# 8-head attention: output selection and one over the denominators multiplied into the values as each two heads leave PSUM

### What does this kernel compute?

```python
ms = _topk_mask(ss, K)
md = _topk_mask(sd, K)
ss_g = ss * ms
sd_g = sd * md
q = jnp.einsum('bthed,bthe->bhtd', q5, sd_g)
k = jnp.einsum('bthed,bthe->bhtd', k5, ss_g)
v = jnp.einsum('bthed,bthe->bhtd', v5, ss_g)
attn = jax.nn.softmax(jnp.einsum('bhid,bhjd->bhij', q * scale, k), axis=-1)
out = jnp.einsum('bhij,bhjd->bihd', attn, v)
o5 = jnp.einsum('bthd,dm->bthm', out, Wo).reshape(b, t, H, E, DIM)
return jnp.einsum('bthem,bthe->btm', o5, md)
```

### What does the change do?

The selection `md` is multiplied by one over the denominators into a small tile `zgate`, for two heads and both tiles at a time; two multiplies, one for each tile, write the values of these two heads from PSUM into all five experts' places of `zg`, two buffers that lie in memory shared with other stages. `ho` and `copies_z` go. GpSimd folds `zg` after its sums of the next batch's projections. In the last batch GpSimd adds the second and third pair of heads to the first as they arrive, and VectorE adds the last pair and makes `z` of both tiles.

```diff
...
@@ -189,9 +189,9 @@
               (0, (I, M_ROWS), F32), (I * M_ROWS, (W0,), F32), (I * M_ROWS + W0, (2, W0), F32), (I * M_ROWS + 3 * W0, (3, W0), BF16),
               *((HALVES_AT + k * NT * P // 2, (NT, P), F16) for k in range(4)))
 
-        m.xnT, m.cT, m.vx, m.ho, m.aoT, m.xdTh, m.xdTl = share("work0", 3 * NT * P + NT * NH0,
+        m.xnT, m.cT, m.vx, zg0, m.aoT, m.xdTh, m.xdTl = share("work0", 3 * NT * P + NT * NH0,
               (0, (NT, P), F32), (NT * P, (NT, P), F32), (2 * NT * P, (NT, NH0, DH0 + 1), F32),
-              (0, (I, HD1), F32), (0, (I, HP2, P), F32),
+              (0, (E1, H1, DH1), F32), (0, (I, HP2, P), F32),
               (2 * NT * P, (NT, P), F16), (2 * NT * P + NT * P // 2, (NT, P), F16))
 
         m.xt = sb("xt", [P, NT, D])
@@ -243,10 +243,12 @@
         m.xT32 = sb("xT32", [P, I, P])
         m.n2 = sb("n2", [P, I, D])
 
-        m.q2h = sb("q2h", [P, 4, S], F16)
-        m.q2l = sb("q2l", [P, 4, S], F16)
-        m.k2h = sb("k2h", [P, 2, 2 * S], F16)
-        m.k2l = sb("k2l", [P, 2, 2 * S], F16)
+        m.q2h, m.q2l, m.k2h, m.k2l, m.weT, zg1 = share("late", 4 * 512 + NT * P,
+              (0, (4, S), F16), (512, (4, S), F16), (1024, (2, 2 * S), F16), (1536, (2, 2 * S), F16), (2048, (NT, P), F32),
+              (0, (E1, H1, DH1), F32))
+        m.weT = m.weT[0:E3]
+        m.zg = (zg0, zg1)
+        m.zgate = sb("zgate", [P, I, 2, E1])
         m.nmax = sb("nmax", [P, 2, I, 2], BF16)
 
         m.lg = sb("lg", [P, NT, E3])
@@ -534,8 +538,8 @@
 
 
             def turn_z(b, i):
-                if isinstance(b, int) and i == 1:
-                    pe.wait_ge(s.z_last, 1)
+                if isinstance(b, int):
+                    pe.wait_ge(s.z_last, i + 1)
                 else:
                     pe.wait_ge(s.z_sum, b * I + (i + 1))
                 for c in range(3):
@@ -751,29 +755,48 @@
                 for c in chunks3[1]:
                     gate_products(b + 1, c, SUMS + b * GROUPS + c // E1)
                 if h >= 5 and h % 2 == 1:
-                    o = (h - 5) // 2
-                    dve.wait_ge(s.O_ready, b * H1 + (2 * o + 2 + RING))
-                    O = bank_O[o % 2][:, 0:4 * (DH1 + 1)].rearrange("p (h i c) -> p h i c", h=2, i=I)
-                    den = m.den[:, 4 * (o % 2):4 * (o % 2) + 4]
-                    ch.link(dve.reciprocal(den.rearrange("p (h i) -> p h i", h=2), O[:, :, :, DH1]))
-                    dst = m.ho[:, :, 2 * o * DH1:(2 * o + 2) * DH1].rearrange("p i (h c) -> p h i c", h=2)
-                    for hh in range(2):
-                        ins = dve.tensor_tensor(dst[:, hh, :, :], O[:, hh, :, 0:DH1], wide(den[:, 2 * hh:2 * hh + 2], DH1), ALU.mult)
-                    ins.then_inc(s.O_free, 1)
+                    values_gated(b, (h - 5) // 2, more)
                 for c in chunks3[2]:
                     gate_products(b + 1, c, SUMS + b * GROUPS + c // E1)
                 if more:
                     for k in turns_of(h):
                         split_qk(b + 1, k)
 
-            def copies_z(b, i, z_group):
-                if i == 0:
-                    dve.wait_ge(s.O_free, b * O1 + (O1 + RING))
-                dve.wait_ge(s.prod_free, z_group - 1)
-                md = m.topm[:, b * I + i, G1:2 * G1].rearrange("p (h e) -> p h e", h=H1)
-                for e in range(E1):
-                    ins = dve.tensor_tensor(heads8(m.prod[:, i, e, :]), heads8(m.ho[:, i, :]), wide(md[:, :, e], DH1), ALU.mult)
-                ins.then_inc(s.z_ready, 1)
+            def values_gated(b, o, more):
+                dve.wait_ge(s.O_ready, b * H1 + (2 * o + 2 + RING))
+                O = bank_O[o % 2][:, 0:4 * (DH1 + 1)].rearrange("p (h i c) -> p h i c", h=2, i=I)
+                den = m.den[:, 4 * (o % 2):4 * (o % 2) + 4].rearrange("p (h i) -> p h i", h=2)
+                ch.link(dve.reciprocal(den, O[:, :, :, DH1]))
+                of_batch = m.topm[:, :, :].rearrange("p (b i) g -> p b i g", b=B)[:, b, :, :]
+                md = of_batch[:, :, G1 + 2 * o * E1:G1 + 2 * (o + 1) * E1].rearrange("p i (h e) -> p i h e", h=2)
+                share_of = den.rearrange("p h i -> p i h").unsqueeze(3).to_broadcast([P, I, 2, E1])
+                ch.link(dve.tensor_tensor(m.zgate[:, :, :, :], md, share_of, ALU.mult))
+                if o == 0:
+                    dve.wait_ge(s.z_free, b * I + I)
+                for i in range(I):
+                    dst = m.zg[i][:, :, 2 * o:2 * o + 2, :]
+                    val = O[:, :, i, 0:DH1].unsqueeze(1).to_broadcast([P, E1, 2, DH1])
+                    g = m.zgate[:, i, :, :].rearrange("p h e -> p e h").unsqueeze(3).to_broadcast([P, E1, 2, DH1])
+                    ins = dve.tensor_tensor(dst, val, g, ALU.mult)
+                    if o == H1 // 2 - 1:
+                        ins.then_inc(s.z_ready, 1)
+                        if not more:
+                            sum_last(b, i)
+                if o == H1 // 2 - 1:
+                    dve.wait_ge(s.z_ready, b * I + I)
+                    dve.sem_inc(s.O_free, 1)
+                else:
+                    ins.then_inc(s.O_free, 1)
+                    if not more:
+                        dve.wait_ge(s.O_free, b * O1 + (o + 1 + RING))
+                        dve.sem_inc(s.z_pair, 1)
+
+            def sum_last(b, i):
+                dve.wait_ge(s.z_ready, b * I + i + 1)
+                dve.wait_ge(s.z_fold, I)
+                t = m.zg[i]
+                ch.link(dve.tensor_tensor(t[:, :, 0:2, :], t[:, :, 0:2, :], t[:, :, 6:8, :], ALU.add))
+                dve.tensor_tensor(m.z[:, i, :].rearrange("p (e c) -> p e c", e=E1), t[:, :, 0, :], t[:, :, 1, :], ALU.add).then_inc(s.z_last, 1)
 
             def add_x2(b, i):
                 dve.wait_ge(s.wo_ready, b * I + (i + 1 + 1))
@@ -796,12 +820,8 @@
                 ch.loop(b, DVE_STEPS_B)
                 for h in range(HEAD_STEPS, STEPS):
                     step(b, h, True)
-                z_group = SUMS + b * GROUPS + SUMS
-                copies_z(b, 0, z_group)
                 for h in range(HEAD_STEPS):
                     step(b + 1, h, False)
-                    if h == 0:
-                        copies_z(b, 1, z_group + 1)
                     if h == 1:
                         split_v(b + 1)
                     if h == 4:
@@ -816,15 +836,6 @@
                     latent_norm(dve, early, k - 1)
                 if r == 0 and k < 2:
                     latent_stats(dve, stats, early, k)
-            z_group = SUMS + (B - 1) * GROUPS
-            for i in range(I):
-                copies_z(B - 1, i, z_group + i)
-
-            dve.wait_ge(s.z_ready, B * I)
-            t = m.prod[:, 1, :, :].rearrange("p e (h c) -> p e h c", h=H1)
-            ch.link(dve.tensor_tensor(t[:, :, 0:4, :], t[:, :, 0:4, :], t[:, :, 4:8, :], ALU.add))
-            ch.link(dve.tensor_tensor(t[:, :, 0:2, :], t[:, :, 0:2, :], t[:, :, 2:4, :], ALU.add))
-            dve.tensor_tensor(m.z[:, 1, :].rearrange("p (e c) -> p e c", e=E1), t[:, :, 0, :], t[:, :, 1, :], ALU.add).then_inc(s.z_last, 1)
             for b in early:
                 latent_split(dve, b, bank_S[b % 2])
             for i in range(I):
@@ -858,18 +869,27 @@
                 if more:
                     for k in range(SUMS):
                         sums(b + 1, k)
+                    for i in range(I):
+                        pool.wait_ge(s.z_ready, b * I + (i + 1))
+                        t = m.zg[i]
+                        ch.link(pool.tensor_tensor(t[:, :, 0:4, :], t[:, :, 0:4, :], t[:, :, 4:8, :], ALU.add))
+                        ch.link(pool.tensor_tensor(t[:, :, 0:2, :], t[:, :, 0:2, :], t[:, :, 2:4, :], ALU.add))
+                        pool.tensor_tensor(m.z[:, i, :].rearrange("p (e c) -> p e c", e=E1), t[:, :, 0, :], t[:, :, 1, :], ALU.add).then_inc(s.z_sum, 1)
+                        pool.wait_ge(s.z_sum, b * I + (i + 1))
+                        pool.sem_inc(s.z_free, 1)
                 else:
                     for k in range(2):
                         latent_rstd(k)
+                        pool.wait_ge(s.z_pair, k + 2)
+                        for i in range(I):
+                            t, at = m.zg[i], 2 * (k + 1)
+                            ins = pool.tensor_tensor(t[:, :, 0:2, :], t[:, :, 0:2, :], t[:, :, at:at + 2, :], ALU.add)
+                            if k == 0:
+                                ch.link(ins)
+                            else:
+                                ins.then_inc(s.z_fold, 1)
+                    for k in range(2):
                         split(N_W1 + 2 + k)
-                for i in range(I if more else 1):
-                    pool.wait_ge(s.z_ready, b * I + (i + 1))
-                    t = m.prod[:, i, :, :].rearrange("p e (h c) -> p e h c", h=H1)
-                    ch.link(pool.tensor_tensor(t[:, :, 0:4, :], t[:, :, 0:4, :], t[:, :, 4:8, :], ALU.add))
```

(13 more changed lines are left out.)

### Where does the old version spend its time?

One profiled execution on the slowest core, in us unless ns is written; L12 is line 12 of the kernel. 1 busy time (PEld: TensorE's weight loads), 2 busy tenths in 40 slices (PEclk: granted clock), 3 DMA queues, 4 the chain that ended last, 5 costly groups with the idle time before them and its releaser, 6 DMA issues.

```text
span 761.9 us, 15577 instructions
## 1 busy us (share of the span) xinstructions
PE 610.9 (80%) x5721; PEld 387.8 (51%) x5721; DVE 569.0 (75%) x1043; ACT 324.3 (43%) x565; POOL 417.5 (55%) x349
## 2 busy tenths in 40 slices
PE   6399756798468658838428899999999998799997
PEld 5277522354244335325313456666666665566766
DVE  4837899659969985995976777667667766489887
ACT  2433200231132132113213787767858766455661
POOL 5424254417636652769593756656656666346652
PEclk9999977769779858965556999999999999989999
DMA  7311100000000000003310000000000000000001
GB/s 190 90 34 29 55 1 0 0 2 1 0 2 0 0 0 0 0 0 97 96 28 0 2 2 2 2 2 2 2 2 2 2 2 2 1 1 0 0 0 28
DMA packets 14163, 12.95 MB, mean 17 GB/s; under 512 B 3120, under 2 KB 11936, under 8 KB 14112
## 3 DMA queue, kind: packets, MB, share of 16 engines
q1 hardware_dynamic: 14112, 12.25, 5.6%
HBM read 11.72 MB, written 0.52 MB: 16 GB/s over the span
## 4 chain that ended last, share of the span: by engine, by line
PE 57%; DVE 28%; issue 7%; ACT 3%; POOL 3%; DVEq 1%; DMA 1%; ACTq 0%; SPq 0%; POOLq 0%; PEld 0%
DVE work L717 5%; PE banks L1034 5%; PE banks L1712 5%; DVE work L775 4%; PE banks L1041 4%; PE banks L950 3%; PE banks L465 3%; PE banks L1059 3%; PE banks L1019 2%; PE banks L952 2%; PE banks L951 2%; PE banks L1067 2%; PE banks L1422 2%; PE banks L1061 2%; PE banks L1060 2%
## 5 line engine op out<-in xcount | busy, mean ns | idle before, releaser
L1361 POOL TENSOR_TENSOR attn<-work,attn 128x512 f16<-128x512 f32 (+1 forms) x96 | 141.9, 1481 | 94.8 <-ACT attn L1160 94.8
L1250 DVE TENSOR_REDUCE nmax<-banks 128x2 bf16<-128x1024 f32 x64 | 78.3, 1223 | 21.5 <-PE banks L1019 21.3
L717 DVE TENSOR_TENSOR work<-banks,gatev 128x512 f32<-128x512 f32 x120 | 79.3, 684 | 15.8 <-PE banks L467 15.3
L465 PE MATMUL banks<-weights,xbTh 128*128 128x512 f16 x120 | 50.7, 422 | 28.2 <-DVE work L717 26.7
L1469 POOL TENSOR_SCALAR work<-work 128x512 f16<-128x512 f32 x64 | 53.0, 851 | 35.7 <-ACT work L1401 33.1
L1159 ACT ACTIVATE work<-banks,maskbias 128x512 f32<-128x512 f32 x64 | 44.3, 692 | 59.7 <-PE banks L1041 59.7
L845 POOL TENSOR_TENSOR work<-work 128x512 f32<-128x512 f32 x24 | 30.5, 1269 | 66.6 <-DVE work L717 64.6
L1407 DVE TENSOR_TENSOR work<-work 128x512 f16<-128x512 f32 x64 | 57.1, 949 | 12.2 <-POOL work L1469 12.2
L1712 PE MATMUL banks<-ident,work 128*128 128x128 f32 x276 | 53.3, 331 | 8.5 <-DVE work L1912 3.0
L490 PE MATMUL banks<-attn 64*128 64x256 f16 x64 | 22.1, 360 | 47.0 <-ACT work L631 37.9
L1059 PEld LDWEIGHTS banks<-work,attn 128*128 128x128 f16 x512 | 46.8, 97 | 18.8 <-POOL attn L1361 10.8
(11 more groups left out here) (275 smaller groups left out, 1922.2 us busy)
## 6 DMA issues: line engine op xcount, KB each, us to landing
stage<-in_L_ffn_w SPq DMA_DIRECT2D x8, 512.0 KB, 3.9
stage<-in_L_ffn_Wkv SPq DMA_DIRECT2D x4, 640.0 KB, 3.9
stage<-in_L_ffn_Wq SPq DMA_DIRECT2D x2, 640.0 KB, 5.1
xt<-in_x SPq DMA_DIRECT2D x1, 512.0 KB, 4.2
ct<-in_ctx SPq DMA_DIRECT2D x1, 512.0 KB, 5.5
wo<-in_L_xattn_Wo SPq DMA_DIRECT2D x1, 512.0 KB
stage<-in_L_xattn_Wv SPq DMA_DIRECT2D x1, 512.0 KB, 3.7
stage<-in_L_xattn_Wq SPq DMA_DIRECT2D x1, 512.0 KB, 3.5
```

Of the source, the lines that this page charges most:

```text
L465: pe.matmul(o, xh, wh, start=True, stop=False)
L717: dve.tensor_tensor(heads8(m.prod[:, k, e, :]), heads8(bank_pj[c % 2][:, :]), wide(g, DH1), ALU.mult).then_inc(s.prod_ready, 1)
L1250: dve.tensor_reduce(m.nmax[:, p % 2, i, :], banks[:, 6:8, :], AX.X, ALU.max, negate=True).then_inc(s.c_max_done, 1)
L1361: pool.tensor_tensor(m.Pl[:, p % 2, kts, :], m.Pf[:, kts, :], m.Ph[:, p % 2, kts, :], ALU.subtract).then_inc(s.c_P_lo, 1)
```

### How long did it take before?

| | |
|---|---|
| time, median of 3 runs | 764.87 us (764.4 to 769.9) |
| span of the profiled execution, first to last instruction | 761.9 us (the profiled execution's own time is not recorded) |
| mean granted TensorE clock | 0.880 of full speed |
| TensorE busy (matmul) | 610.9 us, 80% |
| VectorE busy | 569.0 us, 75% |
| GpSimd busy | 417.5 us, 55% |
| ScalarE busy | 324.3 us, 43% |

### What did the forecast say?

VectorE was taken to set the pace in the 8-head attention. Three turns at 5 us saved plus about 3 in the last batch gave 18 us, taken as 17: 748 us, between 740 and 758.

### What happened to the run time?

Change in run time: -0.45%.

The changed kernel takes 761.56 us (median of 20 runs) where the kernel before takes 764.33 us (20 runs); the ratio is 0.9955, with a 95% interval of 0.9937 to 0.9974. That is 2.8 us faster, where 16 less than these 764.33 us had been forecast. Times of one kernel lie in clusters some us apart, and the comparisons leave disturbed executions out, so kernels are compared here by their ratio to the kernel before, and stretches of a trace by their own length.

The account below looks back on a forecast made before the run.

Parts of the forecast that it names:

- 15 us won in three loop turns: 8-head attention loop: per turn 11.2 us less copies, 5.2 more projection steps, about 1 newly exposed, so 5 saved.
- 1 held back for a lower clock or late buffers: Whole kernel: of the 18 us summed, 17 were taken, leaving 1 us for lower TensorE clock or late buffers.
- the sum for the last batch: Last batch: some 13 us of copies and fold become two short folds; pairs cost 5 us more; nets about 3.
- four small multiplies for two heads: 8-head attention: every two heads get two 128x640 multiplies out of PSUM instead of four of 128x128.
- the forecast's eight for a batch: 8-head attention: eight 640-wide multiplies take 6.5 us for a batch instead of 2.3 us for eight small ones.
- GpSimd's folds start earlier by about what VectorE gains: Between batches: GpSimd's folds move earlier about as much as VectorE gains, so the output projection should not wait longer.
- stretched final sums: End of the last batch: two short folds that GpSimd's splits may stretch, about 3 us each.
- 640-wide multiply: 8-head attention on VectorE: one 128x640 multiply out of PSUM estimated at 0.82 us, with no stretching beside GpSimd.
- the case that would have made the kernel slower: Five-fold PSUM broadcast doubles each 640-wide multiply: 32 add 26 us, about 774 us; slower by over 1% had chance 0.04.
- small gate products: 8-head attention on VectorE: four small gate products with their waits add about 1 us for a batch.

### Why was the prediction wrong?

The forecast was 748 us: 15 us won in three loop turns, 3 in the last batch, 1 held back for a lower clock or late buffers. The measured time is 761.6 us against 764.3.

**The main cause is the last batch.** It became 5.2 us longer (48.6 us instead of 43.4; 5.8 in a second trace) where 3 us less were forecast, because VectorE there waits behind GpSimd and works beside it. With GpSimd's four splits of the last layer's weights (each makes two half-precision parts of one piece, 3.2 us) moved behind the last batch, that batch took 38.8 us, 4.6 less than in the kernel before, and the kernel 749.5 us, a ratio of 0.9762 (0.9711 to 0.9813) to the kernel before.

**The step that failed** is the sum for the last batch: 13 us of copies and fold less, 6 us of short folds and 5 us in the pairs of heads more. It had no term for what GpSimd does to VectorE's other work there, a wait of 2.4 us and norms that are 4.7 us longer. (By its own terms the sum is 2 us less, not 3. The forecast also speaks of four small multiplies for two heads; the kernel before had two, and the forecast's eight for a batch are right.)

The wait was put at nothing by the sentence that GpSimd's folds start earlier by about what VectorE gains. It was meant for the output projection, and nothing asked what GpSimd does next. At the end of the third turn its two folds start 3.6 us earlier (at 328.41 instead of 332.04 us, right behind the last sum of the projections) and end 5.7 us earlier (340.33 instead of 346.06), while VectorE and TensorE finished the third batch 12.6 us earlier. Behind the folds come five splits of 3.2 us each, and then the reciprocal deviations for the norms of the latents (the rows of the three finished batches, which VectorE prepares for the 16-head attention in lines that the change doesn't touch). Before the change GpSimd was done with the splits 0.56 us ahead of VectorE; after it VectorE waits 2.43 us for the deviations. With two of the five splits moved behind the new additions the first norm started 2.8 us earlier. The same move in the kernel before left its start at 11.2 us behind the third batch: GpSimd's order became a cost only when VectorE got faster.

**The second and larger half: instructions that nobody changed got longer.** The forecast allowed for stretched final sums, about 3 us each; they took 1.3 us (the first tile) and 3.8 us. It had no term for the two norms, beside which GpSimd's new additions of 128x640 (1.53 us each) and its splits now run: the second, six operations of 128x128, took 7.35 us instead of 4.06. One such operation takes 0.33 us undisturbed; five of these six ended within 0.1 us of the end of a GpSimd instruction, after 1.1 to 2.1 us. What makes it long is GpSimd's work without a gap, not the additions as such: beside the two additions alone the six took 4.04 us, and with the folding of the last batch put back as it was, beside one split, 3.13 us; in the kernel before, with two splits in a row put beside them and no additions, 6.61 us. The last batch took 44.9 us with that old folding, 48.6 with the additions and the splits behind them, and 38.8 with the additions and the last four splits moved away. A gate product of 20 elements took 2.05 us beside a split and 0.18 us without one. The Trainium skill, "SBUF — State Buffer", section "Who interferes with whom", says that a VectorE instruction with two inputs in SBUF contends with GpSimd instructions that read SBUF, and that the forms of `tensor_scalar` that use both ports do too, while one with at most one SBUF input outside those forms does not. The trace agrees as far as it goes (which form these `tensor_scalar` have, it doesn't show): the gate product (two SBUF inputs) 2.05 against 0.18 us, the norm (`tensor_scalar`) 7.35 against 3.13 us, and the multiplies with one input in PSUM 0.81 to 0.83 us throughout.

**The loop was nearly right.** 15 us were forecast, 12.8 and 13.3 measured. The 640-wide multiply was estimated at 0.82 us and took 0.82; the case that would have made the kernel slower, a multiply of twice that length, did not arise. The small gate products took 0.34 us on average in the loop (4.06 us for 12), somewhat more than the 0.25 us each, waits included, that the forecast allowed.

**The experts took the rest, at a lower clock.** In the second trace, whose time is near the median, the experts (the stage from the last maximum of the 16-head attention to the end of the kernel) took 129.0 us instead of 121.5 at a mean granted clock of 0.93 instead of 0.96; the forecast held back 1 us for this. 4.3 of the 7.5 us are lost early in the stage (ScalarE's third block of four activations starts 40.9 us into it instead of 36.6), the other 3.2 near its end. TensorE's windows at the start and near the end of the stage, the kernel before (columns: window, length, busy us of PE, PEld, DVE, ACT, POOL with instructions, granted clock, DMA share, GB/s):

```profile
640.00:645.00 5.00, 3.59 (x70) 2.81 (x70) 2.82 (x5) 1.92 (x3) 4.88 (x4) 1.00 0.01 3
...
750.00:755.00 5.00, 2.76 (x31) 2.22 (x29) 4.43 (x12) 0.00 (x0) 0.33 (x1) 1.00 0.00 0
755.00:760.00 5.00, 3.76 (x56) 3.47 (x53) 2.58 (x9) 0.00 (x0) 0.00 (x0) 0.99 0.18 52
```

and the changed kernel's second trace:

```profile
629.00:634.00 5.00, 3.59 (x60) 2.98 (x60) 2.10 (x5) 1.57 (x2) 4.85 (x4) 0.72 0.01 3
...
744.00:749.00 5.00, 2.75 (x18) 2.15 (x16) 3.95 (x12) 0.00 (x0) 0.00 (x0) 0.83 0.00 0
749.00:754.00 5.00, 5.00 (x49) 4.80 (x46) 1.17 (x4) 0.00 (x0) 0.00 (x0) 0.50 0.19 52
```

Near the end TensorE has a window of less work in both (2.76 and 2.75 us busy of 5); in one execution it goes on at 2.4 GHz, in the other it falls to 1.2 GHz (0.50) in that window. The work of this stage is the same in both kernels. Whether the change makes such executions more frequent stays open: the first trace of the changed kernel has 123.1 us there, and the kernel with the cleared last batch has 128.9 and is still faster than the changed one (ratios of 0.9762 and 0.9955 to the kernel before). No run was made that holds this clock fixed.

### What carries over to other kernels?

When an engine is made faster, follow the engine beside it in program order past the place of the change: what it does next without waiting (here five weight splits) may be what the faster engine soon waits for. Work given to GpSimd is not free for VectorE even where VectorE never waits for its result, if VectorE's instructions there read two tiles from SBUF or are `tensor_scalar`, as here; additions of 1.5 us with splits right behind them cost more in stretched norms than they saved at the end (48.6 against 44.9 us), and with the splits out of the way they paid (38.8 us). Count the stretches of a trace one by one, since a gain in one of them (12.8 us) can be almost hidden in the total (2.8 us).

### What was not expected of the hardware?

Operations of VectorE that take 0.33 us undisturbed took 1.1 to 2.1 us in a row beside GpSimd and ended, five of six, within 0.1 us of the end of one of its instructions. An instruction of 20 elements on VectorE took between 0.18 and 2.05 us, and the longest fell beside GpSimd's split of 2.13 us. GpSimd's addition of 640 elements took 1.53 us in the last batch and 2.04 us in a fold beside VectorE. And an unchanged stage of some 120 us, the experts, took 121.5, 123.1 and 129.0 us in three traces, at a mean granted clock of 0.96, 0.96 and 0.93.
